# Expert rows turned on TensorE, matmul columns taken from the counts, and last gathers that wait for single sums

## The chip, the cores and the metric

One Trainium2 chip, eight cores, one program on all of them. The metric is the device time of the slowest core in microseconds, lower is better.

## The reference, cut to what matters

Each core holds 2048 of the 2 x 8192 tokens (D = 1024). Windowed attention, two layer norms and a feed-forward layer come first and are not touched. Then a mixture of eight experts, two per token, and a last layer norm:

```python
logits = t @ Wg.T + bg
probs = jax.nn.softmax(logits, axis=-1)
topw, topi = jax.lax.top_k(probs, K)                  # K = 2, E = 8
topw = topw / jnp.sum(topw, axis=-1, keepdims=True)
combine = jnp.sum(jax.nn.one_hot(topi, E) * topw[..., None], axis=1)
def body(acc, packed):
    w1e, w2e, ce = packed
    gate, up = jnp.split(t @ w1e.T, 2, axis=-1)       # each 1024 wide
    return (acc + ce[:, None] * ((silu(gate) * up) @ w2e.T), None)
out, _ = jax.lax.scan(body, jnp.zeros_like(t), (w1, w2, combine.T))
x = layernorm(x + out)
```

## The kernel before

The routed rows are scattered to a table `xs` in HBM with room for CAP = 640 rows per expert (there is a separate path for more). For each expert the 640 rows are brought into SBUF with D on the partitions: for the first expert by plain loads and transposes on TensorE, for the others by one transposing DMA on SyncE's queue. Gate and up are 16 units of 2 x 8 matmuls with 320 columns each (two halves of the 640 rows); ScalarE takes the Silu and VectorE multiplies. The second product makes five tiles of 128 rows, ScalarE evicts the left 512 columns, VectorE the right, and SyncE's queue, which is in order, stores the tile to a table `os`. Weights (12 MB in HBM per expert, cast on the way) go into two buffers, loaded on GpSimd's queue as the buffer's earlier reader passes. During the last expert the results of the first seven are gathered and summed by VectorE (32 sums); then the last expert's results are gathered and summed, squared by ScalarE, scaled and stored.

Of the kernel before, what the change touches and what calls it, by code (L numbers as in the profile page):

```python
# [158 lines left out]
class Core:  # L159
# [36 lines left out]
    def memory(self):  # L196
# [32 lines left out]
        self.cnt8 = put("cnt8", [128, 16], I32)  # L229
# [7 lines left out]
        self.shiftc = put("shiftc", [128, 1], F32)  # L237

# [42 lines left out]
        self.u2 = put("u2", [128, 2, D], F32, rows)  # L281
        self.og = put("og", [128, NOG, D], BF16, ring)
# [50 lines left out]
    def banks(self):  # L333
        nc = self.nc

        def banks(*wanted):
            with ExitStack() as ctx:
                return [ctx.enter_context(nc.psum_tensor(n, [128, c], d)) for n, c, d in wanted]


        self.pyt, self.ps0, self.ps1, self.pv, self.pl = banks(
            ("pyt", 1024, BF16), ("ps0", 1024, F32), ("ps1", 1024, F32), ("pv", 1024, F32), ("pl", 512, F32))
        self.ps = (self.ps0, self.ps1)

        found = banks(("pyt_f", 1024, BF16), ("ps_f", 1024, F32), ("pr0", 512, F32), ("pr1", 512, F32))
        self.pr = found[2:4]
        self.plg, self.ppo = self.pl[:, 0:8], self.pl[:, 8:16]

        six = [(f"p{n}{i}", 512, F32) for i in range(3) for n in "gu"]
        found = banks(*six, ("pob0", 512, F32), ("pob1", 512, F32))  # L350
        self.pgu, self.pob = [found[2 * i:2 * i + 2] for i in range(3)], found[6:8]

        self.px = banks(*[(n + "_x", c, d) for n, c, d in six], ("px0", 1024, BF16), ("px1", 1024, BF16))[6:8]

    def semaphores(self):
# [18 lines left out]
        self.first_turned = sem("first_turned")  # L374
# [10 lines left out]
        self.first_even = sem("first_even")  # L385
# [3 lines left out]
        self.done_even = sem("done_even")  # L389
# [23 lines left out]
        self.first_odd = sem("first_odd")  # L413
# [4 lines left out]
        self.centred = sem("centred")  # L418
        self.done_odd = sem("done_odd")
# [19 lines left out]
        self.d_first = [sem(f"d_fr{i}") for i in range(NST)]  # L439
        self.d_xt = [sem(f"d_xt{i}") for i in range(2)]  # L440
# [142 lines left out]

def tensor_experts(k):
    pe = k.nc.tensor
    for st in range(NST):
        pe.wait_ge(k.d_first[st], 16)
        if st >= 2:
            pe.wait_ge(k.first_odd if st % 2 else k.first_even, st // 2)
        for kc in range(FC):  # L590
            ins = pe.transpose(k.px[st % 2][:, 128 * kc:128 * kc + 128], first_row(k, st)[:, 128 * kc:128 * kc + 128],
                               k.idb[:])
        ins.then_inc(k.first_turned, 1)
    pe.wait_ge(k.first_even, (NST + 1) // 2)
    pe.wait_ge(k.first_odd, NST // 2)
    for e in range(NE):
        b = e % 2
        if e:
            pe.wait_ge(k.d_xt[b], 16 * ((e + 1) // 2))
        for h in range(2):  # L600
            for g in range(FC):
# [5 lines left out]
                for hu, ps in enumerate(k.pgu[u % 3]):  # L607
                    for kc in range(FC):
                        at = 256 * kc + 128 * hu
                        ins = pe.matmul(ps[:, 0:HALF], k.e1[b][:, g, at:at + 128],  # L610
                                        k.xt[:, b, kc, HALF * h:HALF * h + HALF], start=(kc == 0), stop=(kc == FC - 1))
                ins.then_inc(k.gated, 1)
        for st in range(NST):
# [4 lines left out]
            if st == HALF // 128:  # L618
                pe.wait_ge(k.acted, 16 * e + 16)
            for nb in range(2):  # L620
                if n:
                    pe.wait_ge(k.out_right if nb else k.out_left, n)
                for jc in range(FC):
                    ins = pe.matmul(k.pob[nb][:], k.a[:, jc, 128 * st:128 * st + 128],  # L624
                                    k.e2[b][:, jc, 512 * nb:512 * nb + 512], start=(jc == 0), stop=(jc == FC - 1))
# [3 lines left out]
def first_row(k, st):  # L629

    return bass.AP(k.a, 1024 * st, [[FC * CAP, 128], [1, D]])
# [64 lines left out]
def scalar_experts(k):  # L696
    act = k.nc.scalar
    for st in range(0, NST, 2):
        act.wait_ge(k.first_turned, st + 1)
        act.activation(k.xt[:, 0, :, 128 * st:128 * st + 128], bass.AP(k.px[0], 0, [[1024, 128], [128, FC], [1, 128]]),  # L700
                       AF.Copy, bias=0.0, scale=1.0).then_inc(k.first_even, 1)
    for e in range(NE):
        for u in range(16 * e, 16 * e + 16):
            act.wait_ge(k.gated, u + 1)
            if u >= 3:
                act.wait_ge(k.acted, u - 2)
            act.activation(k.sg[:, u % 3, :], k.pgu[u % 3][0][:, 0:HALF], AF.Silu, bias=0.0, scale=1.0  # L707
                           ).then_inc(k.silued, 1)
        for n in range(NST * e, NST * e + NST):
# [3 lines left out]
            act.activation(k.osb[:, n % 3, 0:512], k.pob[0][:], AF.Copy, bias=0.0, scale=1.0).then_inc(k.out_left, 1)  # L713

# [3 lines left out]
def vector_front(k):  # L718
# [25 lines left out]
    v.tensor_copy(k.cnt8[0:1, 0:8], k.pl[0:1, 0:8]).then_inc(k.counts, 1)  # L744
    v.max(k.v8[0:1, 0, :], k.pl[0:1, 0:8]).then_inc(k.counts, 1)
    v.wait_ge(k.counts, 2)
    v.tensor_copy(k.cnt8[0:1, 8:9], k.v8[0:1, 0, 0:1]).then_inc(k.counts, 1)

# [193 lines left out]
def vector_experts(k):  # L942
    v = k.nc.vector
    for st in range(1, NST, 2):
        v.wait_ge(k.first_turned, st + 1)
        v.tensor_copy(k.xt[:, 0, :, 128 * st:128 * st + 128],
                      bass.AP(k.px[1], 0, [[1024, 128], [128, FC], [1, 128]])).then_inc(k.first_odd, 1)
    vector_split(k, v)
    row = 0
    for e in range(NE):  # L950
        for u in range(16 * e, 16 * e + 16):
            v.wait_ge(k.silued, u + 1)
            if e and u == 16 * e:
                v.wait_ge(k.expert_out, 2 * NST * e)
            h, g = divmod(u % 16, FC)
            v.tensor_mul(k.a[:, g, HALF * h:HALF * h + HALF], k.sg[:, u % 3, :], k.pgu[u % 3][1][:, 0:HALF]  # L956
                         ).then_inc(k.acted, 1)
# [17 lines left out]
    for g, (t0, t1) in enumerate(GROUPS):  # L975
        for t in range(t0, t1):
# [4 lines left out]
            v.wait_ge(k.total, t + 1)  # L981
            v.tensor_scalar_mul(k.stats[:, t, 0:1], k.stats[:, t, 0:1], -1.0 / D).then_inc(k.centred, 1)
            for q in finished(g, t):
                vector_finish(k, v, q)
    for t in range(*GROUPS[-1]):
        vector_finish(k, v, t)


def vector_sum(k, v, i):
# [3 lines left out]
    if i == 0:  # L993
        v.wait_ge(k.d_back, 16 * SPILL)
# [21 lines left out]
def finished(g, t):  # L1016

    if not g:
        return []
    (t0, t1), (q0, q1) = GROUPS[g], GROUPS[g - 1]  # L1020
    return [q for q in range(q0, q1) if (q - q0) * (t1 - t0) // (q1 - q0) == t - t0]


def scalar_end(k):
    act = k.nc.scalar
    for g, (t0, t1) in enumerate(GROUPS):
        for t in range(t0, t1):
            act.wait_ge(k.centred, t + 1)
            act.activation(k.sq[:, t, :], k.u(t), AF.Square, bias=k.stats[:, t, 0:1], scale=1.0,
                           accum_out=k.stats[:, t, 1:2]).then_inc(k.squared, 1)  # L1030
            for q in finished(g, t):
                scalar_finish(k, act, q)
    for t in range(*GROUPS[-1]):
        scalar_finish(k, act, t)


def scalar_finish(k, act, t):
    if t % 2 == 0:
        x = k.u(t)
        act.wait_ge(k.scale_step, 3 * group_of(t) + 3)  # L1040
        act.activation(x, x, AF.Identity, bias=k.shift[:, t:t + 1], scale=k.inv[:, t:t + 1]).then_inc(k.done_even, 1)
# [140 lines left out]
def gpsimd_experts(k):  # L1182
    g = k.nc.gpsimd

    for st in range(NST):
        g.wait_ge(k.d_first[st], 16)
    for b in range(FC + 2):
        load_block(k, g, 1, b)
    for e in range(NE):
        if e == NE - 1:  # L1190
            gpsimd_sums(k, g)
        if e == 1:
            for t in range(SPILL):
# [10 lines left out]
    g.wait_ge(k.summed, 2 * NT)  # L1204
    for t in range(8):
        gather_last(k, g, t)
    for i, (t0, t1) in enumerate(GROUPS):
        gpsimd_scales(k, g, i, t0, t1)
        for t in range(min(t0 + 8, NT) if i else 8, min(t1 + 8, NT)):
            gather_last(k, g, t)  # L1210


def gpsimd_sums(k, g):
# [4 lines left out]
    for i in range(2 * NT):  # L1218
# [3 lines left out]
        if 1 <= i <= 15:  # L1222
            g.wait_ge(k.gated, 16 * (NE - 1) + i)
# [9 lines left out]
def gpsimd_scales(k, g, i, t0, t1):  # L1233
# [82 lines left out]
def sync_experts(k):  # L1316
# [240 lines left out]
def build():  # L1557
# [13 lines left out]
    sync_end(k)  # L1571
    return k.nc
# [82 lines left out]
```

## Time and profile before

| what | value |
|---|---|
| time before, median of 3 runs | 1275.86 us (1262.83 to 1378.68) |
| the profiled execution's own time | 1263.39 us |
| its span (slowest core; all cores 1243.3 to 1262.2) | 1262.2 us |
| TensorE matmul / weight load busy | 1035.4 us (82%) / 562.2 us (45%) |
| VectorE / ScalarE / GpSimd busy | 496.1 / 438.9 / 333.3 us |
| chain that ended last: TensorE, DMA, issue, VectorE, SyncE's queue | 52%, 16%, 9%, 8%, 5% |
| software DMA queue / hardware DMA queue, share of 16 engines' span | 67.0% / 15.7% |

The profile is of one execution, and the span is that of its slowest core. Busy time of the engines overlaps, so the shares are not parts of a sum; the chain, followed back from the last instruction, is. Lines named L610 and so on are those of the kernel printed above.

### The profile page before, as it was taken

To read this page: it belongs to the slowest core of one execution; us is meant where nothing else is said; L and a number is where in the kernel's file an instruction comes from. 1 tells how busy PE (TensorE), PEld (TensorE's weight loads), DVE (VectorE), ACT (ScalarE), POOL (GpSimd) and SP (SyncE) were. 2 spreads that over 40 slices of the span, in tenths; PEclk is the share of its full clock that TensorE was granted. 3 is DMA by queue.
4 is the path that set the end of the run, shared out by engine and by line. 5 is a ranking of instruction groups with operands and counts; after the bars stand their busy time and mean duration, and the time that the engine had idled before them with its cause. 6 is when DMAs were issued, how large, how long until landed. Compare 5 with 4: busy or idle time off the path is not lost.

```text
span 1262.2 us, 20083 instructions; the slowest of 8 cores (1243.3 to 1262.2 us)
## 1 busy us (share of the span) xinstructions
PE 1035.4 (82%) x6947; PEld 562.2 (45%) x7040; DVE 496.1 (39%) x1138; ACT 438.9 (35%) x581; POOL 333.3 (26%) x516
## 2 busy tenths in 40 slices
PE   5766889968889889998999439993999999999810
PEld 2443434424444344444444227561756657565400
DVE  2463221736336654366316612220222222224775
ACT  5775640146651376613431111110111112121126
POOL 2231340414313343234431221110101011003664
PEclk9887999979899999999999759996999999999965
DMA  9997999999964999559948269998989889832437
GB/s 185 190 159 146 159 162 251 208 239 174 176 116 85 192 138 171 103 93 178 180 83 170 67 124 177 185 215 170 168 174 170 177 170 171 171 70 87 138 94 281
DMA packets 114379, 200.96 MB, mean 159 GB/s; under 512 B 45522, under 2 KB 53842, under 8 KB 112224
## 3 DMA queue, kind: packets, MB, share of 16 engines
q0 software_dynamic: 58768, 142.79, 67.0%
q1 hardware_dynamic: 55504, 56.79, 15.7%
q8 instruction: 61, 1.00, 0.3%
q14 instruction: 46, 0.38, 0.1%
HBM read 262.86 MB, written 40.89 MB: 241 GB/s over the span
## 4 chain that ended last, share of the span: by engine, by line
PE 52%; DMA 16%; issue 9%; DVE 8%; SPq 5%; POOL 4%; ACT 4%; another core or an unknown queue 1%; DVEq 0%; POOLq 0%; ACTq 0%
PE pr L501 13%; PE pg L610 9%; PE pu L610 9%; PE pob L624 9%; PE pr L517 6%; DMA w1s<-W1p 6%; SPq L1328 5%; DMA w2s<-W2p 3%; PE ps L477 2%; DMA kqp<-x0f 2%; PE pv L536 2%; DMA og<-os,rowi 1%; DMA x0s<-x 1%; POOL inv L1144 1%; ACT ep L662 1%
## 5 line engine op out<-in xcount | busy, mean ns | idle before, releaser
L501 PE MATMUL pr<-yt,w1s 128*128 128x512 bf16 x851 | 215.6, 396 | 38.2 <-DMA w1s<-W1p 21.8
L517 PE MATMUL pr<-w2s,h 128*128 128x512 bf16 x996 | 226.8, 381 | 2.8 <-DMA w2s<-W2p 0.9
L517 PEld LDWEIGHTS pr<-w2s,h 128*128 128x128 bf16 x1024 | 97.6, 98 | 116.6 <-issue 6.5
L501 PEld LDWEIGHTS pr<-yt,w1s 128*128 128x128 bf16 x888 | 81.6, 101 | 145.2 <-issue 69.8
L956 DVE TENSOR_TENSOR a<-sg,pu 128x320 bf16<-128x320 bf16 x128 | 62.3, 486 | 196.6 <-ACT sg L707 196.6
L707 ACT ACTIVATE sg<-pg 128x320 bf16<-128x320 f32 x128 | 55.9, 437 | 240.1 <-PE pu L610 240.1
L647 ACT ACTIVATE h<-pr,b1s 128x512 bf16<-128x512 f32 x128 | 87.7, 685 | 114.8 <-PE pr L501 114.8
L662 ACT ACTIVATE e<-ps,shiftc 128x1024 bf16<-128x1024 f32 x105 | 116.7, 1111 | 31.4 <-PE ps L477 30.2
L764 DVE TENSOR_TENSOR e<-e,msk 128x512 bf16<-128x512 bf16 (+1 forms) x105 | 38.7, 370 | 174.3 <-ACT e L662 174.2
L1162 POOL DMA_DIRECT2D w1s<-W1p x111 | 63.6, 574 | 138.6 <-PE pr L501 111.0
L624 PE MATMUL pob<-e2b,a 128*128 128x512 bf16 x312 | 70.8, 385 | 24.6 <-ACT osb L713 20.7
L610 PE MATMUL pg<-xt,e1b 128*128 128x320 bf16 x512 | 80.8, 301 | 2.7 <-DVE a L956 2.7
L610 PE MATMUL pg<-xt,e1a 128*128 128x320 bf16 x512 | 81.7, 303 | 1.5 <-ACT xt L700 1.5
L610 PE MATMUL pu<-xt,e1a 128*128 128x320 bf16 x512 | 81.1, 302 | 0.0
L610 PE MATMUL pu<-xt,e1b 128*128 128x320 bf16 x512 | 80.9, 301 | 0.0
L968 DVE CAST osb<-pob 128x512 bf16<-128x512 f32 x40 | 27.6, 691 | 118.7 <-PE pob L624 95.7
L624 PE MATMUL pob<-e2a,a 128*128 128x512 bf16 x312 | 68.8, 379 | 1.2 <-ACT osb L713 0.7
L713 ACT ACTIVATE osb<-pob 128x512 bf16<-128x512 f32 x40 | 23.9, 597 | 130.5 <-PE pob L624 93.2
L662 ACT ACTIVATE ep<-ps,shiftc 128x1024 bf16<-128x1024 f32 x55 | 58.5, 1113 | 16.6 <-PE ps L477 15.6
L610 PEld LDWEIGHTS pg<-xt,e1a 128*128 128x128 bf16 x512 | 50.7, 99 | 22.6 <-issue 1.7
L610 PEld LDWEIGHTS pg<-xt,e1b 128*128 128x128 bf16 x512 | 50.2, 98 | 23.6 <-issue 3.3
L624 PEld LDWEIGHTS pob<-e2b,a 128*128 128x128 bf16 x320 | 31.5, 99 | 63.2 <-issue 28.0
(138 smaller groups left out, 1252.7 us busy)
## 6 DMA issues: line engine op xcount, KB each, us to landing
w1s<-W1p POOLq DMA_DIRECT2D x111, 256.0 KB, 9.0
e1a<-w1tt POOLq DMA_DIRECT2D x32, 512.0 KB, 12.6
e1b<-w1tt POOLq DMA_DIRECT2D x32, 512.0 KB, 14.1
xs<-ub SPq DMA_DIRECT2D x4, 2560.0 KB, 52.8
os<-osb SPq DMA_DIRECT2D x40, 256.0 KB, 4.9
x0s<-x SPq DMA_DIRECT2D x18, 512.0 KB, 9.2
w2s<-W2p POOLq DMA_DIRECT2D x16, 512.0 KB, 20.4
x0s<-b POOLq DMA_DIRECT2D x16, 512.0 KB, 10.4
```

The costliest lines, as they stand in the source:

```text
L501: ins = pe.matmul(k.pr[q % 2][:], w1[:, 128 * kc:128 * kc + 128], k.yt[:, kc, :], start=(kc == 0), stop=(kc == FC - 1))
L517: ins = pe.matmul(k.pr[d % 2][:], k.h[:, jc, 128 * j:128 * j + 128], k.w2s[:, jc, 512 * nb:512 * nb + 512], start=(jc == 0), stop=(jc == 31))
L610: ins = pe.matmul(ps[:, 0:HALF], k.e1[b][:, g, at:at + 128], k.xt[:, b, kc, HALF * h:HALF * h + HALF], start=(kc == 0), stop=(kc == FC - 1))
L624: ins = pe.matmul(k.pob[nb][:], k.a[:, jc, 128 * st:128 * st + 128], k.e2[b][:, jc, 512 * nb:512 * nb + 512], start=(jc == 0), stop=(jc == ...
L647: act.activation(k.h[:, m, :], k.pr[m % 2][:], AF.Relu, bias=k.b1s[:, m:m + 1], scale=1.0).then_inc(k.hidden, 1)
L662: act.activation(e[:, place, :], ps[:], AF.Exp, bias=k.shiftc[:, 0:1], scale=1.0).then_inc(k.exped, 1)
L707: act.activation(k.sg[:, u % 3, :], k.pgu[u % 3][0][:, 0:HALF], AF.Silu, bias=0.0, scale=1.0).then_inc(k.silued, 1)
L764: v.tensor_mul(ap, ap, mk).then_inc(k.masked, 1)
L956: v.tensor_mul(k.a[:, g, HALF * h:HALF * h + HALF], k.sg[:, u % 3, :], k.pgu[u % 3][1][:, 0:HALF]).then_inc(k.acted, 1)
L968: v.tensor_copy(k.osb[:, n % 3, 512:1024], k.pob[1][:]).then_inc(k.out_right, 1)
L1162: g.dma_start(out=k.w1(n), in_=bass.AP(k.W1p.tensor, (n % 32) * 128 * 1024, [[1024, 128], [1, 1024]])).then_inc(k.d_w1[W1_AT[n][0]], 16)
L1328: sp.dma_start_transpose(out=k.xt[:, (e + 1) % 2, :, :], in_=bass.AP(k.xs.tensor, (e + 1) * CAP * D, [[D, CAP], [1, D]])).then_inc(k.d_xt[ ...
```

## The change

- The rows of every expert are loaded plainly in five tiles (a ring of four, `xrow`) and turned by TensorE transposes between units of the expert before; ScalarE and VectorE copy the tiles to `xt` in turn. The transposing DMA is gone. Tiles 0, 1 and 3, 4 hold every second row of the first 512, tile 2 the rows from 512 on, so that both halves hold about half of the rows that are there.
- The number of columns of gate and up (all but the first three units), and of the third tile's second product, is read from the expert's count into a register of TensorE. VectorE works these numbers out of the counts.
- In the last expert ScalarE evicts both halves of each tile. The gathers of the sums wait for fewer units, the last gathers wait for the single sum that frees their buffer, and the mean is no longer divided in a step of its own before the square. Finished tiles are scaled later and shared out anew: ten by VectorE, six by ScalarE.
- Spilled tiles are read back in two parts (four with the second expert, two with the seventh), and a Silu on one column stands ahead of ScalarE's part.

```diff
         self.e2 = (put("e2a", [128, FC, D], BF16, ring + 32768), put("e2b", [128, FC, D], BF16, arena + 32768))
         self.u4 = put("u4", [128, 4, D], F32, arena + 49152)
         self.u2 = put("u2", [128, 2, D], F32, rows)
+        self.xrow = put("xrow", [128, 4, D], BF16, rows)
         self.og = put("og", [128, NOG, D], BF16, ring)
         self.sq = put("sq", [128, NT, D], BF16, arena)
...
     return ins
+def tile_rows(st):
+    return ((0, 2), (256, 2), (512, 1), (1, 2), (257, 2))[st]
+def tile_cols(st):
+    return (0, 128, None, HALF, HALF + 128)[st]
+def table_tile(table, e, st):
+    row, step = tile_rows(st)
+    return bass.AP(table.tensor, (CAP * e + row) * D, [[step * D, 128], [1, D]])
+def turned_cols(k, e, st):
+    b, at = e % 2, tile_cols(st)
+    if at is None:
+        return ((k.xt[:, b, :, 256:HALF], 0, 64), (k.xt[:, b, :, HALF + 256:CAP], 64, 64))
+    return ((k.xt[:, b, :, at:at + 128], 0, 128),)
+TURNED_AT = [{1: 3, 3: 4, **{5 + 2 * i: 5 + i for i in range(NST)}}]
+TURNED_AT += [{2 + 3 * i: NST * e + NST + i for i in range(NST)} for e in range(1, NE - 1)] + [{}]
+def wait_turned(k, engine, n):
+    engine.wait_ge(k.turn_even, (n + 1) // 2)
+    if n > 1:
+        engine.wait_ge(k.turn_odd, n // 2)
 def tensor_experts(k):
     pe = k.nc.tensor
-    for st in range(NST):
-        pe.wait_ge(k.d_first[st], 16)
-        if st >= 2:
-            pe.wait_ge(k.first_odd if st % 2 else k.first_even, st // 2)
-        for kc in range(FC):
-            ins = pe.transpose(k.px[st % 2][:, 128 * kc:128 * kc + 128], first_row(k, st)[:, 128 * kc:128 * kc + 128],
-                               k.idb[:])
-        ins.then_inc(k.first_turned, 1)
-    pe.wait_ge(k.first_even, (NST + 1) // 2)
-    pe.wait_ge(k.first_odd, NST // 2)
+    for n in range(3):
+        tensor_rows(k, pe, n)
+    pe.wait_ge(k.counts, 8)
+    filled, third = pe.shape_register(0), pe.shape_register(1)
+    n_half, n_third = pe.alloc_register("n_half"), pe.alloc_register("n_third")
     for e in range(NE):
         b = e % 2
-        if e:
-            pe.wait_ge(k.d_xt[b], 16 * ((e + 1) // 2))
+        pe.reg_load(n_half, k.cnt8[0:1, 16 + e:17 + e])
+        pe.move_shape([filled], [[(1, n_half)]])
         for h in range(2):
+            if e == 0:
+                wait_turned(k, pe, 5 if h else 3)
+            elif h == 0:
+                wait_turned(k, pe, NST * (e + 1))
             for g in range(FC):
                 u = 16 * e + 8 * h + g
...
                 for hu, ps in enumerate(k.pgu[u % 3]):
                     for kc in range(FC):
                         at = 256 * kc + 128 * hu
-                        ins = pe.matmul(ps[:, 0:HALF], k.e1[b][:, g, at:at + 128],
-                                        k.xt[:, b, kc, HALF * h:HALF * h + HALF], start=(kc == 0), stop=(kc == FC - 1))
+                        x = k.xt[:, b, kc, HALF * h:HALF * h + HALF]
+                        if u < 3:
+                            ins = pe.matmul(ps[:, 0:HALF], k.e1[b][:, g, at:at + 128], x,
+                                            start=(kc == 0), stop=(kc == FC - 1))
+                        else:
+                            ins = pe.matmul(ps[:, 0:HALF].shape_from_register(filled), k.e1[b][:, g, at:at + 128],
+                                            x.shape_from_register(filled), start=(kc == 0), stop=(kc == FC - 1))
                 ins.then_inc(k.gated, 1)
+                if u % 16 in TURNED_AT[e]:
+                    if e:
+                        pe.wait_ge(k.out_left, NST * e)
+                        pe.wait_ge(k.out_right, NST * e)
+                    tensor_rows(k, pe, TURNED_AT[e][u % 16])
+        pe.reg_load(n_third, k.cnt8[0:1, 24 + e:25 + e])
+        pe.move_shape([third], [[(1, n_third)]])
         for st in range(NST):
             n = NST * e + st
             if st == 0:
                 pe.wait_ge(k.d_e[b][FC // 2], 32 * (e // 2 + 1))
                 pe.wait_ge(k.acted, 16 * e + 8)
-            if st == HALF // 128:
+                if e + 1 < NE:
+                    wait_turned(k, pe, NST * (e + 2))
+            if st == 2:
                 pe.wait_ge(k.acted, 16 * e + 16)
             for nb in range(2):
                 if n:
                     pe.wait_ge(k.out_right if nb else k.out_left, n)
                 for jc in range(FC):
-                    ins = pe.matmul(k.pob[nb][:], k.a[:, jc, 128 * st:128 * st + 128],
-                                    k.e2[b][:, jc, 512 * nb:512 * nb + 512], start=(jc == 0), stop=(jc == FC - 1))
+                    w2 = k.e2[b][:, jc, 512 * nb:512 * nb + 512]
+                    rows = k.a[:, jc, 128 * st:128 * st + 128]
+                    if st == 2:
+                        ins = pe.matmul(k.pob[nb][:].shape_from_register(third), rows, w2.shape_from_register(third),
+                                        start=(jc == 0), stop=(jc == FC - 1))
+                    else:
+                        ins = pe.matmul(k.pob[nb][:], rows, w2, start=(jc == 0), stop=(jc == FC - 1))
                 ins.then_inc(k.expert_out, 1)
-def first_row(k, st):
-    return bass.AP(k.a, 1024 * st, [[FC * CAP, 128], [1, D]])
+def tensor_rows(k, pe, n):
+    pe.wait_ge(k.d_row[n % 4], 16 * (n // 4 + 1))
+    if n >= 2:
+        pe.wait_ge(k.turn_odd if n % 2 else k.turn_even, n // 2)
+    for kc in range(FC):
+        ins = pe.transpose(k.px[n % 2][:, 128 * kc:128 * kc + 128], k.xrow[:, n % 4, 128 * kc:128 * kc + 128], k.idb[:])
+    ins.then_inc(k.turned, 1)
...
 def scalar_experts(k):
     act = k.nc.scalar
-    for st in range(0, NST, 2):
-        act.wait_ge(k.first_turned, st + 1)
-        act.activation(k.xt[:, 0, :, 128 * st:128 * st + 128], bass.AP(k.px[0], 0, [[1024, 128], [128, FC], [1, 128]]),
-                       AF.Copy, bias=0.0, scale=1.0).then_inc(k.first_even, 1)
+    act.activation(k.warm[:], k.shiftc[:], AF.Silu, bias=0.0, scale=1.0)
+    scalar_rows(k, act, 0)
+    scalar_rows(k, act, 2)
     for e in range(NE):
         for u in range(16 * e, 16 * e + 16):
...
                 act.wait_ge(k.acted, u - 2)
             act.activation(k.sg[:, u % 3, :], k.pgu[u % 3][0][:, 0:HALF], AF.Silu, bias=0.0, scale=1.0
                            ).then_inc(k.silued, 1)
+            n = TURNED_AT[e].get(u % 16, 1)
+            if n % 2 == 0:
+                scalar_rows(k, act, n)
         for n in range(NST * e, NST * e + NST):
             act.wait_ge(k.expert_out, 2 * n + 1)
             if n >= 3:
                 act.wait_ge(k.d_os[n % 3], 16 * (n // 3))
             act.activation(k.osb[:, n % 3, 0:512], k.pob[0][:], AF.Copy, bias=0.0, scale=1.0).then_inc(k.out_left, 1)
+            if e == NE - 1:
+                act.wait_ge(k.expert_out, 2 * n + 2)
+                act.activation(k.osb[:, n % 3, 512:1024], k.pob[1][:], AF.Copy, bias=0.0, scale=1.0
+                               ).then_inc(k.out_right, 1)
+def scalar_rows(k, act, n):
+    act.wait_ge(k.turned, n + 1)
+    parts = turned_cols(k, *divmod(n, NST))
+    for out, at, cols in parts:
+        ins = act.activation(out, bass.AP(k.px[0], at, [[1024, 128], [128, FC], [1, cols]]), AF.Copy, bias=0.0, scale=1.0)
+    ins.then_inc(k.turn_even, 1)
...
         vector_norm2(k, v, s)
         vector_route(k, v, s)
     v.wait_ge(k.counted, 1)
-    v.tensor_copy(k.cnt8[0:1, 0:8], k.pl[0:1, 0:8]).then_inc(k.counts, 1)
+    n, cols, third = k.lgt[0:1, 0, :], k.lgt[0:1, 1, :], k.mk[0:1, 0, :]
+    v.tensor_copy(n, k.pl[0:1, 0:8]).then_inc(k.counts, 1)
     v.max(k.v8[0:1, 0, :], k.pl[0:1, 0:8]).then_inc(k.counts, 1)
     v.wait_ge(k.counts, 2)
     v.tensor_copy(k.cnt8[0:1, 8:9], k.v8[0:1, 0, 0:1]).then_inc(k.counts, 1)
+    v.tensor_scalar(cols, n, 0.5, 0.75, ALU.mult, ALU.add).then_inc(k.counts, 1)
+    v.tensor_scalar(third, n, -512.0, 512.0, ALU.add, ALU.mult).then_inc(k.counts, 1)
+    v.wait_ge(k.counts, 4)
+    v.scalar_tensor_tensor(cols, n, -256.0, cols, ALU.add, ALU.max).then_inc(k.counts, 1)
+    v.wait_ge(k.counts, 5)
+    v.tensor_scalar(k.cnt8[0:1, 24:32], third, 512.0, 1.0, ALU.min, ALU.max).then_inc(k.counts, 1)
+    v.wait_ge(k.counts, 6)
+    v.tensor_scalar(k.cnt8[0:1, 16:24], cols, float(HALF), 1.0, ALU.min, ALU.max).then_inc(k.counts, 1)
...
     vector_split(k, v)
     row = 0
...
             if e and u == 16 * e:
                 v.wait_ge(k.expert_out, 2 * NST * e)
             h, g = divmod(u % 16, FC)
-            v.tensor_mul(k.a[:, g, HALF * h:HALF * h + HALF], k.sg[:, u % 3, :], k.pgu[u % 3][1][:, 0:HALF]
-                         ).then_inc(k.acted, 1)
+            for at, c0, c1 in (((384, 0, 256), (HALF, 256, HALF)) if h else ((0, 0, HALF),)):
+                ins = v.tensor_mul(k.a[:, g, at:at + c1 - c0], k.sg[:, u % 3, c0:c1], k.pgu[u % 3][1][:, c0:c1])
+            ins.then_inc(k.acted, 1)
+            n = TURNED_AT[e].get(u % 16, 0)
+            if n % 2:
+                vector_rows(k, v, n)
             if e == NE - 1:
                 vector_sum(k, v, row)
                 row += 1
-        for n in range(NST * e, NST * e + NST):
-            if e == NE - 1:
-                vector_sum(k, v, row)
-                row += 1
-            v.wait_ge(k.expert_out, 2 * n + 2)
-            if n >= 3:
-                v.wait_ge(k.d_os[n % 3], 16 * (n // 3))
-            v.tensor_copy(k.osb[:, n % 3, 512:1024], k.pob[1][:]).then_inc(k.out_right, 1)
-            if e == NE - 1:
-                vector_sum(k, v, row)
-                row += 1
+        if e < NE - 1:
+            for n in range(NST * e, NST * e + NST):
+                v.wait_ge(k.expert_out, 2 * n + 2)
+                if n >= 3:
+                    v.wait_ge(k.d_os[n % 3], 16 * (n // 3))
+                v.tensor_copy(k.osb[:, n % 3, 512:1024], k.pob[1][:]).then_inc(k.out_right, 1)
     while row < 2 * NT:
...
             v.wait_ge(k.d_og[t // 2], 96)
             v.scalar_tensor_tensor(x, k.og[:, t, :], k.wlast[:, t:t + 1], x, ALU.mult, ALU.add,
                                    accum_out=k.stats[:, t, 0:1]).then_inc(k.total, 1)
-            v.wait_ge(k.total, t + 1)
-            v.tensor_scalar_mul(k.stats[:, t, 0:1], k.stats[:, t, 0:1], -1.0 / D).then_inc(k.centred, 1)
-            for q in finished(g, t):
+            for q in FINISHED.get(t, ()):
                 vector_finish(k, v, q)
-    for t in range(*GROUPS[-1]):
-        vector_finish(k, v, t)
+def vector_rows(k, v, n):
+    v.wait_ge(k.turned, n + 1)
+    parts = turned_cols(k, *divmod(n, NST))
+    for out, at, cols in parts:
+        ins = v.tensor_copy(out, bass.AP(k.px[1], at, [[1024, 128], [128, FC], [1, cols]]))
+    ins.then_inc(k.turn_odd, 1)
 def vector_sum(k, v, i):
     t, q = divmod(i, 2)
     x = k.u(t)
-    if i == 0:
-        v.wait_ge(k.d_back, 16 * SPILL)
+    if i in (0, 8):
+        v.wait_ge(k.d_back, 16 * (SPILL if i else 4))
     v.wait_ge(k.d_og[t % 8], 32 * (t // 8 + 1))
     if q:
...
     return next(g for g, (t0, t1) in enumerate(GROUPS) if t0 <= t < t1)
-def finished(g, t):
-    if not g:
-        return []
-    (t0, t1), (q0, q1) = GROUPS[g], GROUPS[g - 1]
-    return [q for q in range(q0, q1) if (q - q0) * (t1 - t0) // (q1 - q0) == t - t0]
+FINISHED = {6: (0, 1), 7: (2, 3), 10: (4, 5), 11: (6, 7), 14: (8, 9), 15: (10, 11, 12, 13, 14, 15)}
+BY_VECTOR = (1, 2, 3, 5, 7, 9, 10, 11, 13, 15)
+BY_SCALAR = (0, 4, 6, 8, 12, 14)
 def scalar_end(k):
     act = k.nc.scalar
     for g, (t0, t1) in enumerate(GROUPS):
...
+            act.wait_ge(k.total, t + 1)
+            act.activation(k.sq[:, t, :], k.u(t), AF.Square, bias=k.stats[:, t, 0:1], scale=-float(D),
                            accum_out=k.stats[:, t, 1:2]).then_inc(k.squared, 1)
-            for q in finished(g, t):
+            for q in FINISHED.get(t, ()):
                 scalar_finish(k, act, q)
-    for t in range(*GROUPS[-1]):
-        scalar_finish(k, act, t)
 def scalar_finish(k, act, t):
-    if t % 2 == 0:
+    if t in BY_SCALAR:
         x = k.u(t)
-        act.wait_ge(k.scale_step, 3 * group_of(t) + 3)
-        act.activation(x, x, AF.Identity, bias=k.shift[:, t:t + 1], scale=k.inv[:, t:t + 1]).then_inc(k.done_even, 1)
+        act.wait_ge(k.scale_step, 4 * group_of(t) + 4)
+        act.activation(x, x, AF.Identity, bias=k.shift[:, t:t + 1], scale=k.inv[:, t:t + 1]).then_inc(k.done_scalar, 1)
...
 def gpsimd_experts(k):
     g = k.nc.gpsimd
-    for st in range(NST):
-        g.wait_ge(k.d_first[st], 16)
+    for st in range(4):
+        g.wait_ge(k.d_row[st], 16)
     for b in range(FC + 2):
         load_block(k, g, 1, b)
     for e in range(NE):
         if e == NE - 1:
             gpsimd_sums(k, g)
         if e == 1:
-            for t in range(SPILL):
+            for t in range(4):
+                g.dma_start(out=k.u(t), in_=spilled(k, t)).then_inc(k.d_back, 16)
+        if e == NE - 2:
+            g.wait_ge(k.turned, NST * NE)
+            for t in range(4, SPILL):
                 g.dma_start(out=k.u(t), in_=spilled(k, t)).then_inc(k.d_back, 16)
         if e + 2 < NE:
...
                 load_block(k, g, e + 2, b)
     for q in range(3):
         g.wait_ge(k.d_os[q], 16 * len(range(q, NST * NE, 3)))
-    g.wait_ge(k.summed, 2 * NT)
-    for t in range(8):
-        gather_last(k, g, t)
     for i, (t0, t1) in enumerate(GROUPS):
+        for t in range(*((0, 9), (9, 13), (13, NT))[i] if i < 3 else (0, 0)):
+            g.wait_ge(k.summed, NT + t + 1)
+            gather_last(k, g, t)
         gpsimd_scales(k, g, i, t0, t1)
-        for t in range(min(t0 + 8, NT) if i else 8, min(t1 + 8, NT)):
-            gather_last(k, g, t)
...
         if i >= NOG:
             g.wait_ge(k.summed, i - NOG + 1)
-        if 1 <= i <= 15:
-            g.wait_ge(k.gated, 16 * (NE - 1) + i)
+        if 2 <= i <= 15:
+            g.wait_ge(k.gated, 16 * (NE - 1) + 2 * i // 3)
         n = (NE - 1) * CAP
...
     n = t1 - t0
     col = lambda at: bass.AP(k.stats, 2 * t0 + at, [[2 * NT, 128], [2, n]])
     g.wait_ge(k.squared, t1)
-    g.tensor_scalar(k.var4[:, 0:n], col(1), 1.0 / D, EPS, ALU.mult, ALU.add).then_inc(k.scale_step, 1)
-    g.wait_ge(k.scale_step, 3 * i + 1)
+    g.tensor_scalar(k.var4[:, 0:n], col(1), 1.0 / D ** 3, EPS, ALU.mult, ALU.add).then_inc(k.scale_step, 1)
+    g.tensor_scalar_mul(k.shift[:, t0:t1], col(0), -1.0 / D).then_inc(k.scale_step, 1)
+    g.wait_ge(k.scale_step, 4 * i + 1)
     g.tensor_tensor(k.inv[:, t0:t1], k.var4[:, 0:n], k.half[:, 0:n], ALU.pow).then_inc(k.scale_step, 1)
-    g.wait_ge(k.scale_step, 3 * i + 2)
-    g.wait_ge(k.centred, t1)
-    g.tensor_mul(k.shift[:, t0:t1], col(0), k.inv[:, t0:t1]).then_inc(k.scale_step, 1)
+    g.wait_ge(k.scale_step, 4 * i + 3)
+    g.tensor_mul(k.shift[:, t0:t1], k.shift[:, t0:t1], k.inv[:, t0:t1]).then_inc(k.scale_step, 1)
...
     for r in range(2):
         for q in range(2):
             sp.wait_ge(k.d_scat[r][q], 16 * (NT // 2))
-    for st in range(NST):
-        sp.dma_start(out=first_row(k, st), in_=bass.AP(k.xs.tensor, 128 * st * D, [[D, 128], [1, D]])
-                     ).then_inc(k.d_first[st], 16)
+    for n in range(NST):
+        sync_rows(k, sp, n)
     for e in range(NE):
         if e + 1 < NE:
-            if e:
-                sp.wait_ge(k.gated, 16 * e)
-            sp.dma_start_transpose(out=k.xt[:, (e + 1) % 2, :, :], in_=bass.AP(
-                k.xs.tensor, (e + 1) * CAP * D, [[D, CAP], [1, D]])).then_inc(k.d_xt[(e + 1) % 2], 16)
+            for n in range(NST * (e + 1), NST * (e + 2)):
+                sync_rows(k, sp, n)
         for n in range(NST * e, NST * e + NST):
             sp.wait_ge(k.out_left, n + 1)
             sp.wait_ge(k.out_right, n + 1)
-            sp.dma_start(out=bass.AP(k.os.tensor, 128 * n * D, [[D, 128], [1, D]]), in_=k.osb[:, n % 3, :]
-                         ).then_inc(k.d_os[n % 3], 16)
+            sp.dma_start(out=table_tile(k.os, e, n % NST), in_=k.osb[:, n % 3, :]).then_inc(k.d_os[n % 3], 16)
+def sync_rows(k, sp, n):
+    if n >= 4:
+        sp.wait_ge(k.turned, n - 3)
+    sp.dma_start(out=k.xrow[:, n % 4, :], in_=table_tile(k.xs, *divmod(n, NST))).then_inc(k.d_row[n % 4], 16)
 def sync_end(k):
     sp = k.nc.sync
-    order = [q for g, (t0, t1) in enumerate(GROUPS) for t in range(t0, t1) for q in finished(g, t)]
-    for t in [*order, *range(*GROUPS[-1])]:
-        if t % 2:
-            sp.wait_ge(k.done_odd, t // 2 + 1)
+    for t in range(NT):
+        if t in BY_VECTOR:
+            sp.wait_ge(k.done_vector, BY_VECTOR.index(t) + 1)
         else:
-            sp.wait_ge(k.done_even, t // 2 + 1)
+            sp.wait_ge(k.done_scalar, BY_SCALAR.index(t) + 1)
         sp.dma_start(out=bass.AP(k.out.tensor, 128 * t * D, [[D, 128], [1, D]]), in_=k.u(t)
                      ).then_inc(k.d_out, 16)
...
```

## Rows read from the trace of the kernel before

**Rows 1.** Chain that ended last: start us, us, engine, what, count.

```profile
809.67 63.81 SPq L1328
...
917.69 10.74 PE pob L624 x49
928.48 6.42 PE pob L624 x29
...
969.73 10.74 PE pob L624 x49
```

**Rows 2.** Groups of instructions from 690 us on: line, engine, shapes, busy us, mean ns, idle before.

```profile
L624 PE MATMUL pob<-e2b,a 128*128 128x512 bf16 x312 | 70.8, 385 | 24.6 <-ACT osb L713 20.7 <-DVE osb L968 3.4
...
L610 PEld LDWEIGHTS pu<-xt,e1b 128*128 128x128 bf16 x512 | 50.4, 98 | 20.2
...
L1029 ACT ACTIVATE sq<-x0s,stats 128x1024 bf16<-128x1024 f32 x10 | 11.4, 1140 | 4.3 <-DVE stats L982 4.3
```

**Rows 3.** Timeline of the end: start us, us, engine, line, operation, idle before and releaser.

```profile
1214.42 0.99 POOL L1177 DMA_INDIRECT og<-os,rowlast  x1 [6.34 <-DVE x0s L998]
```

More of the change, by code:

```diff
@@ L228, in memory @@
         self.rt8 = put("rt8", [128, 3, NE], F32)
-        self.cnt8 = put("cnt8", [128, 16], I32)
+        self.cnt8 = put("cnt8", [128, 32], I32)
         self.ovs = put("ovs", [128, 3, NT * 2], F32)
@@ L237, in memory @@
         self.shiftc = put("shiftc", [128, 1], F32)
+        self.warm = put("warm", [128, 1], F32)
         arena = self.at
@@ L373, in semaphores @@
         self.counted = sem("counted")
-        self.first_turned = sem("first_turned")
+        self.turned = sem("turned")
         self.gated = sem("gated")
@@ L384, in semaphores @@
         self.second_weight = sem("second_weight")
-        self.first_even = sem("first_even")
+        self.turn_even = sem("turn_even")
         self.silued = sem("silued")
@@ L388, in semaphores @@
         self.squared = sem("squared")
-        self.done_even = sem("done_even")
+        self.done_scalar = sem("done_scalar")
         self.set = sem("set")
@@ L412, in semaphores @@
         self.split = sem("split")
-        self.first_odd = sem("first_odd")
+        self.turn_odd = sem("turn_odd")
         self.acted = sem("acted")
@@ L417, in semaphores @@
         self.total = sem("total")
-        self.centred = sem("centred")
-        self.done_odd = sem("done_odd")
+        self.done_vector = sem("done_vector")
         self.var1, self.inv1 = sem("var1"), sem("inv1")
@@ L438, in semaphores @@
         self.d_e = [[sem(f"d_e{b}_{g}") for g in range(FC // 2 + 1)] for b in range(2)]
-        self.d_first = [sem(f"d_fr{i}") for i in range(NST)]
-        self.d_xt = [sem(f"d_xt{i}") for i in range(2)]
+        self.d_row = [sem(f"d_row{i}") for i in range(4)]
         self.d_os = [sem(f"d_os{i}") for i in range(3)]
@@ L943, in vector_experts @@
     v = k.nc.vector
[L944 to L947, printed above, removed]
+    vector_rows(k, v, 1)
     vector_split(k, v)
@@ L1001, in vector_finish @@
 def vector_finish(k, v, t):
-    if t % 2:
+    if t in BY_VECTOR:
         x = k.u(t)
-        v.wait_ge(k.scale_step, 3 * group_of(t) + 3)
-        v.tensor_scalar(x, x, k.stats[:, t, 0:1], k.inv[:, t:t + 1], ALU.add, ALU.mult).then_inc(k.done_odd, 1)
+        v.wait_ge(k.scale_step, 4 * group_of(t) + 4)
+        v.tensor_scalar(x, x, k.inv[:, t:t + 1], k.shift[:, t:t + 1], ALU.mult, ALU.add).then_inc(k.done_vector, 1)
 GROUPS = ((0, 4), (4, 8), (8, 12), (12, 14), (14, 16))
@@ L1027, in scalar_end @@
         for t in range(t0, t1):
-            act.wait_ge(k.centred, t + 1)
-            act.activation(k.sq[:, t, :], k.u(t), AF.Square, bias=k.stats[:, t, 0:1], scale=1.0,
+            act.wait_ge(k.total, t + 1)
+            act.activation(k.sq[:, t, :], k.u(t), AF.Square, bias=k.stats[:, t, 0:1], scale=-float(D),
                            accum_out=k.stats[:, t, 1:2]).then_inc(k.squared, 1)
-            for q in finished(g, t):
+            for q in FINISHED.get(t, ()):
                 scalar_finish(k, act, q)
-    for t in range(*GROUPS[-1]):
-        scalar_finish(k, act, t)
 def scalar_finish(k, act, t):
-    if t % 2 == 0:
+    if t in BY_SCALAR:
         x = k.u(t)
-        act.wait_ge(k.scale_step, 3 * group_of(t) + 3)
-        act.activation(x, x, AF.Identity, bias=k.shift[:, t:t + 1], scale=k.inv[:, t:t + 1]).then_inc(k.done_even, 1)
+        act.wait_ge(k.scale_step, 4 * group_of(t) + 4)
+        act.activation(x, x, AF.Identity, bias=k.shift[:, t:t + 1], scale=k.inv[:, t:t + 1]).then_inc(k.done_scalar, 1)
 def gpsimd_front(k):
@@ L1332, in sync_experts @@
             sp.wait_ge(k.out_right, n + 1)
-            sp.dma_start(out=bass.AP(k.os.tensor, 128 * n * D, [[D, 128], [1, D]]), in_=k.osb[:, n % 3, :]
-                         ).then_inc(k.d_os[n % 3], 16)
+            sp.dma_start(out=table_tile(k.os, e, n % NST), in_=k.osb[:, n % 3, :]).then_inc(k.d_os[n % 3], 16)
[3 more added lines that the diff above has]
+    sp.dma_start(out=k.xrow[:, n % 4, :], in_=table_tile(k.xs, *divmod(n, NST))).then_inc(k.d_row[n % 4], 16)
 def sync_end(k):
     sp = k.nc.sync
-    order = [q for g, (t0, t1) in enumerate(GROUPS) for t in range(t0, t1) for q in finished(g, t)]
-    for t in [*order, *range(*GROUPS[-1])]:
-        if t % 2:
-            sp.wait_ge(k.done_odd, t // 2 + 1)
+    for t in range(NT):
+        if t in BY_VECTOR:
+            sp.wait_ge(k.done_vector, BY_VECTOR.index(t) + 1)
         else:
-            sp.wait_ge(k.done_even, t // 2 + 1)
+            sp.wait_ge(k.done_scalar, BY_SCALAR.index(t) + 1)
         sp.dma_start(out=bass.AP(k.out.tensor, 128 * t * D, [[D, 128], [1, D]]), in_=k.u(t)
@@ L1571, in build @@
     sync_end(k)
+    mybir.codegen_inst_isa_subclasses(k.nc)
     return k.nc
```

## The prediction

> Through the eight experts TensorE bounds the kernel: from one expert's second product to the next pass 969.73 − 917.69 = 52.04 us, of which that product takes 10.74 + 6.42 = 17.16 us, so 256 first-product matmuls of 320 columns take 34.9 us, 136 ns each [rows 1]. One break stands out: the transposing load on SyncE's queue holds 63.81 us [rows 1], the stores of results queue behind it, and TensorE idles 20.7 us before a second product, waiting for ScalarE's eviction [rows 2].
>
> With 4096 places over eight experts the mean count is 512, so about 260 columns instead of 320 are left on average. In proportion that is 111 ns a matmul, still above the 98 ns of a weight load [rows 2], and saves 6.4 us an expert; the shortened third tile saves about 1 us more. Five row tiles turned on TensorE are 40 transposes, at 98 ns of weight load 4 us, and two register reads cost perhaps 1 us. Net 2 to 2.5 us an expert, 16 us for seven; the eighth is bounded by VectorE's sums. Without the transposing load the 21 us break goes. The start gains about 2 us (three tiles needed, not five).
>
> The end: before, the last gathers wait for all sums and issue at 1214.42, 47.8 us before the end of the span at 1262.2 [rows 3]. Now they wait for single sums, so the 6.3 us gap ahead of them closes, and sums start denser. ScalarE's sixteen squares of 1.14 us [rows 2] plus read-outs and finishes then set about 35 us. I take 16 us from here.
>
> Sum: 16 + 21 + 2 + 16 = 55 us off an execution of 1263, so 1208; a little given back to the weight stream, which now has less time per expert: 1211 us, range 1188 to 1242. Strongest other way: matmuls whose size comes from a register cannot overlap their weight loads, so 256 x 98 ns add up to 25 us an expert less what the columns save, and the time is about 1370 us. Faster 0.87, within 2% 0.07, slower 0.06.

## The result and the profile after

| | before | changed |
|---|---|---|
| all runs, median (lowest to highest) | 1327.27 us (1262.83 to 1389.33) | 1310.07 us (1302.51 to 1363.13) |
| the profiled execution's own time | 1263.39 us | 1303.06 us |
| its span, slowest core (all cores) | 1262.2 us (1243.3 to 1262.2) | 1302.0 us (1269.5 to 1302.0) |
| TensorE matmul busy | 1035.4 us (82%) | 1020.7 us (78%) |
| chain that ended last: TensorE, DMA | 52%, 16% | 48%, 25% |

The change made the kernel slower: ratio 1.0301, 95% interval 1.0158 to 1.0444. (Some executions of both kernels were disturbed, with the cores of one die at a lower clock; the ratio leaves them out, the medians of all runs do not, which is why these point the other way.) TensorE works 15 us less and the kernel takes 40 us more.

The waits of TensorE from 760 us on, that is from the first expert to the end, say where the time is (engine, line, waited for: us in total, times, longest):

```profile
PE px L694 <- DMA xrow<-xs: 73.2, 6, 16.8
PE pob L684 <- ACT osb L780: 17.1, 7, 7.0
```

The second line answers to the 20.7 us of [rows 2]: that one break is gone, the longest wait for an eviction is now 7.0 us. The first is new: once in each of six experts, the second to the seventh, the transposes wait for a plain load of rows, 12 us on average. The other cores show the same, 66.0 us on core 0 and 72.1 us on core 5. (The 83 us of the expectations below count 10 us more, which TensorE waits for rows ahead of the first expert; the kernel before has 11 us there.) In the chain that ended last (start us, us, engine, what, count) it stands where [rows 1] had one second product follow the next every 52 us:

```profile
795.73 13.06 DMA xrow<-xs
...
860.46 19.48 DMA xrow<-xs
...
926.25 14.91 DMA xrow<-xs
...
986.34 16.08 DMA xrow<-xs
...
1055.17 16.45 DMA xrow<-xs
...
1117.44 16.29 DMA xrow<-xs
```

The timeline around one of them (start us, us, engine, line, operation, idle before and releaser):

```profile
859.31 1.05 POOL L1256 DMA_DIRECT2D e2b<-w2r  x2 [17.16 <-PE pob L684]
859.37 0.94 PE L655 MATMUL pu<-xt,e1a 128*128 128x0 bf16 x8
860.14 0.94 PE L655 MATMUL pg<-xt,e1a 128*128 128x0 bf16 x8
...
860.46 21.13 SPq L1427 DMA_DIRECT2D xrow<-xs  x5
...
862.46 0.94 PE L655 MATMUL pu<-xt,e1a 128*128 128x0 bf16 x8
...
880.18 1.01 PE L694 MATMUL px<-idb,xrow 128*128 128x128 bf16 x8 [16.78 <-DMA xrow<-xs]
...
880.98 1.71 PE L655 MATMUL pg<-xt,e1a 128*128 128x0 bf16 x8
...
882.49 1.71 PE L655 MATMUL pu<-xt,e1a 128*128 128x0 bf16 x8
```

GpSimd issues the second-product weights of a later expert (2 x 1 MB as they land, twice that in HBM) at 859.31. SyncE's queue issues the row loads at 860.46, when the last store of the expert before is off. TensorE wants the first tile at about 863.4, after three units, and gets it at 880.18. In the other five experts the loads are issued 3.1 to 5.2 us before TensorE starts to wait. In the same stretch, 855 to 875 us, the DMA view by queue has (packets, MB, share of the 16 engines' time):

```profile
q0 software_dynamic: 511, 2.70, 86.0%
q1 hardware_dynamic: 548, 0.99, 15.9%
```

The weights take 86% of the engines' time, rows and stores together 16%. And the table by stretches (sum of the stretch, busy us of each engine and instructions, then granted TensorE clock, DMA share, GB/s) shows a second cost of the wait:

```profile
860.00:864.00 4.00, 3.40 (x36) 3.14 (x33) 0.97 (x2) 1.31 (x3) 0.36 (x1) 1.00 1.01 197
864.00:880.00 16.00, 0.00 (x0) 0.00 (x0) 0.49 (x1) 0.00 (x0) 0.00 (x0) 0.63 0.99 168
880.00:884.50 4.50, 4.32 (x27) 3.67 (x28) 0.69 (x1) 0.15 (x1) 0.00 (x0) 0.50 0.59 168
884.50:905.00 20.50, 20.50 (x223) 20.24 (x222) 7.54 (x22) 7.06 (x14) 3.69 (x7) 0.98 0.52 97
```

After 16 us without a matmul the granted clock is 0.50 (1.2 GHz) when work starts again; eight matmuls of this expert then start 1.51 us apart (880.98 to 882.49) where they had started 0.77 us apart (859.37 to 860.14).

From each core's timeline, medians of the eight cores of the profiled execution, with those of the three experiments below:

| kernel | first unit of the first expert to first unit of the last | from there to the end |
|---|---|---|
| before | 390.6 us | 120.2 us |
| changed | 436.9 us | 107.8 us |
| row loads ahead of the stores | 364.2 us | 105.5 us |
| weights held back for the rows | 370.9 us | 105.2 us |
| row loads ahead, full columns | 384.8 us | 112.5 us |

So the end gained 12 us and the experts lost 46 us.

### The profile page after: what moved, and what is told of

Same layout as the page of the kernel before. It is cut to its first block, busy times and chain, and to the rows that moved or that the text cites. A ratio compares the mean times of both kernels' runs of the same rounds, so it can differ in the third digit from the quotient of the medians.

```text
span 1302.0 us, 21125 instructions; the slowest of 8 cores (1269.5 to 1302.0 us)
## 1 busy us (share of the span) xinstructions
PE 1020.7 (78%) x7320; PEld 577.8 (44%) x7336; DVE 508.0 (39%) x1210; ACT 456.7 (35%) x606; POOL 335.2 (26%) x521
## 4 chain that ended last, share of the span: by engine, by line
PE 48%; DMA 25%; issue 9%; DVE 7%; POOL 5%; ACT 4%; another core or an unknown queue 1%; DVEq 0%; SPq 0%; POOLq 0%; ACTq 0%
PE pr L503 12%; PE pg L655 8%; DMA xrow<-xs 8%; PE pu L655 8%; PE pr L519 6%; PE pob L684 6%; DMA w1s<-W1p 5%; DMA os<-osb 4%; DMA w2s<-W2p 3%; PE ps L479 2%; PE pv L538 2%; PE px L694 2%; DMA vtp<-x0v 2%; ACT ep L726 1%
## 5 line engine op out<-in xcount | busy, mean ns | idle before, releaser
L519 PE MATMUL pr<-w2s,h 128*128 128x512 bf16 x1024 | 230.4, 382 | 1.8 <-DMA w2s<-W2p 1.8
L1045 DVE TENSOR_TENSOR a<-sg,pu 128x256 bf16<-128x256 bf16 (+1 forms) x192 | 66.4, 374 | 213.1 <-ACT sg L771 212.3
L694 PE MATMUL px<-idb,xrow 128*128 128x128 bf16 x320 | 28.0, 239 | 83.9 <-DMA xrow<-xs 83.4
L655 PE MATMUL pg<-xt,e1b 128*128 128x0 bf16 x512 | 69.8, 281 | 5.4 <-DVE a L1045 4.1
L684 PE MATMUL pob<-e2b,a 128*128 128x512 bf16 x256 | 62.8, 406 | 11.8 <-ACT osb L780 11.8
L655 PE MATMUL pg<-xt,e1a 128*128 128x0 bf16 x488 | 71.8, 293 | 0.0
L655 PE MATMUL pu<-xt,e1a 128*128 128x0 bf16 x488 | 70.3, 288 | 0.0
L655 PE MATMUL pu<-xt,e1b 128*128 128x0 bf16 x512 | 68.7, 278 | 0.7 <-issue 0.7
L684 PE MATMUL pob<-e2a,a 128*128 128x512 bf16 x256 | 60.3, 394 | 5.5 <-ACT osb L780 5.4
L694 PEld LDWEIGHTS px<-idb,xrow 128*128 128x128 bf16 x320 | 23.5, 107 | 86.9 <-issue 85.7
```

The lines of the kernel that those rows point to most:

```text
L519: ins = pe.matmul(k.pr[d % 2][:], k.h[:, jc, 128 * j:128 * j + 128], k.w2s[:, jc, 512 * nb:512 * nb + 512], start=(jc == 0), stop=(jc == 31))
L655: ins = pe.matmul(ps[:, 0:HALF].shape_from_register(filled), k.e1[b][:, g, at:at + 128], x.shape_from_register(filled), start=(kc == 0), s ...
L684: ins = pe.matmul(k.pob[nb][:], rows, w2, start=(jc == 0), stop=(jc == FC - 1))
L694: ins = pe.transpose(k.px[n % 2][:, 128 * kc:128 * kc + 128], k.xrow[:, n % 4, 128 * kc:128 * kc + 128], k.idb[:])
L1045: ins = v.tensor_mul(k.a[:, g, at:at + c1 - c0], k.sg[:, u % 3, c0:c1], k.pgu[u % 3][1][:, c0:c1])
```

## The experiments

Theory: the row loads stand in SyncE's queue behind the stores of the expert before, are wanted three units later, and land late because a burst of weights is under way. First rival: the DMA engines have no room for this pace, and the rows are only where that shows. Second rival: the loads are slow in themselves.

**Row loads ahead of the stores.** In the loop over experts on SyncE's queue:

```diff
-        if e + 1 < NE:
-            for n in range(NST * (e + 1), NST * (e + 2)):
-                sync_rows(k, sp, n)
+        for n in range(NST * (e + 1) + (4 if e else 0), min(NST * (e + 2) + 4, NST * NE)):
+            sync_rows(k, sp, n)
```

> One edit to the changed kernel: on SyncE's queue the loads of the next-but-one expert's first four row tiles stand ahead of the stores of this expert's results instead of behind them, so they can go as soon as their buffers have been turned. Theory (row loads issued too late, at the end of an expert, landing a median of 16 us later, so that TensorE waits 83 us for them over seven experts): the wait of the transposes for row loads falls from 83 us to under 15 us, and the time falls by 65 to 85 us, to 1215 to 1240 us, 2 to 4% below the kernel before. Rival (the DMA engines have no room for the faster pace, and late rows are only where that shows): the wait moves to the weights or the stores, and the time stays at 1285 us or more.

Measured: 1216.7 and 1219.0 us, beside 1254.8 to 1272.1 us of the kernel before on the same chip. Two more executions, 1239.5 and 1334.9 us, are left out; the first of them is still below the kernel before. TensorE's longest waits from 760 us on, where rows no longer appear:

```profile
PE pob L684 <- ACT osb L780: 20.0, 5, 5.7
PE pg L655 <- DVE a L1045: 4.6, 1, 4.6
PE pob L681 <- DVE osb L1058: 3.6, 4, 1.1
PE pob L681 <- ACT osb L784: 0.7, 1, 0.7
```

Its DMA issues (KB each, median us to landing):

```profile
e1a<-w1tt POOLq DMA_DIRECT2D x32, 512.0 KB, 23.0
...
xrow<-xs SPq DMA_DIRECT2D x40, 256.0 KB, 10.0
```

The wait for rows fell from 73.2 us to none, and the stage of the experts from 436.9 to 364.2 us, by 72.7 us; both came out as the theory had them. The rows still take 10.0 us to land, but nobody waits for that; the first-product weights now land in 23.0 us (13.0 in the changed kernel), and no wait for them shows. The first rival falls as it was put: the DMA engines had room for the pace of the kernel before, and the time did not stay at 1285 us. Its mechanism shows in what is left, though, the 20.0 us of waits for evictions. The timeline has one of them:

```profile
899.00 3.61 PE L684 MATMUL pob<-e2a,a 128*128 128x512 bf16 x16
...
907.21 0.60 ACT L780 ACTIVATE osb<-pob 128x512 bf16<-128x512 f32 x1 [8.50 <-DMA os<-osb]
...
907.95 5.56 PE L684 MATMUL pob<-e2a,a 128*128 128x512 bf16 x16 [5.34 <-ACT osb L780]
```

ScalarE waits 8.50 us for a store to free its buffer, TensorE waits 5.34 us for ScalarE, and then takes 5.56 us for sixteen matmuls that took 3.61 us before. The table by stretches gives the DMA engines as busy throughout these experts (a share of 1.02 from 798 to 953 us, so all of the time), and the granted clock behind the wait as 0.51:

```profile
798.00:953.00 155.00, 141.68 (x1128) 102.44 (x1134) 39.58 (x95) 37.88 (x73) 17.93 (x34) 0.96 1.02 197
908.00:912.00 4.00, 4.00 (x10) 1.47 (x12) 0.26 (x1) 0.32 (x1) 0.00 (x0) 0.51 1.04 210
```

So the engines had little room left beyond that pace. That the weights hold the stores up, as they held the rows up, is likely, but no run here tests it.

**Weights held back for the rows.** Ahead of GpSimd's loads of second-product weights:

```diff
                 if b == FC:
                     g.wait_ge(k.expert_out, 2 * NST * (e + 1))
+                    for n in range(NST * (e + 2), NST * (e + 2) + 4):
+                        g.wait_ge(k.d_row[n % 4], 16 * (n // 4 + 1))
```

> One edit to the changed kernel: row loads are issued where they were, at the end of an expert, but GpSimd issues the two loads of second-product weights, which go at the same moment, only when the four row tiles have landed. Theory (the rows land late because they share the DMA engines with that burst of weights): rows land in 4 to 7 us instead of 16, the wait of the transposes falls from 83 us to 15 to 35 us, and the time falls by 40 to 65 us, to 1240 to 1265 us. Rival (the loads are slow in themselves, by their every-second-row form or by SyncE's queue): they still take about 16 us to land, and the time stays at 1295 us or more.

Measured: 1232.1 to 1240.3 us in four executions (a fifth, 1329.4 us, is left out), ratio to the kernel before 0.9797 (0.9701 to 0.9893). The wait for rows from 760 us on is 19.7 us, and the median landing of a row load 6.4 us instead of 16.0. Its timeline at the same place of an expert:

```profile
958.00 7.83 SPq L1429 DMA_DIRECT2D xrow<-xs  x5
...
964.74 0.69 PE L694 MATMUL px<-idb,xrow 128*128 128x128 bf16 x8 [2.27 <-DMA xrow<-xs]
...
968.00 1.05 POOL L1256 DMA_DIRECT2D e2b<-w2r  x2 [26.87 <-DMA xrow<-xs]
```

The loads are issued as late as before, yet TensorE waits 2.27 us instead of 16.78, because the weights go only at 968.00. The second rival falls: the same loads of every second row are quick when the burst is not beside them. The time fell by a little more than was expected.

**Row loads ahead, full columns.** The first edit, and the two numbers made constant:

```diff
-    v.tensor_scalar(k.cnt8[0:1, 24:32], third, 512.0, 1.0, ALU.min, ALU.max).then_inc(k.counts, 1)
+    v.tensor_scalar(k.cnt8[0:1, 24:32], third, 512.0, 512.0, ALU.min, ALU.max).then_inc(k.counts, 1)
...
-    v.tensor_scalar(k.cnt8[0:1, 16:24], cols, float(HALF), 1.0, ALU.min, ALU.max).then_inc(k.counts, 1)
+    v.tensor_scalar(k.cnt8[0:1, 16:24], cols, float(HALF), float(HALF), ALU.min, ALU.max).then_inc(k.counts, 1)
```

> The kernel with the early row loads, and in it the two column numbers worked out to be 320 and 512 whatever the counts, so that all matmuls are of full size, still with their size from a register. If TensorE bounds the experts once the wait for rows is gone, this takes 25 to 50 us longer than the kernel with the early row loads alone, by the columns saved. If the weight stream bounds them, the two are within 10 us of each other, and the columns bring nothing.

Measured: 1242.2 to 1253.0 us, ratio to the kernel before 0.9856 (0.9753 to 0.996); that is 23 to 36 us above the kernel with the early row loads. That is the low end of what was expected if TensorE bounds the experts. Between the first units of the first and the last expert it takes 384.8 us, 20.6 us more, so there the columns are worth 2.9 us an expert; the last expert and the end take 7.0 us more. With full columns the waits for evictions are all but gone. On core 4, the core of the 20.0 us above, they are

```profile
PE pob L684 <- ACT osb L780: 0.7, 2, 0.4
```

So the counted columns saved TensorE more work than the 20.6 us, and part of what they saved was waited away. The timeline of this kernel at full size, size from a register, with one tile turned in between:

```profile
992.68 1.25 PE L655 MATMUL pg<-xt,e1a 128*128 128x0 bf16 x8
...
993.77 1.25 PE L655 MATMUL pu<-xt,e1a 128*128 128x0 bf16 x8
994.86 0.61 PE L694 MATMUL px<-idb,xrow 128*128 128x128 bf16 x8
...
995.30 1.25 PE L655 MATMUL pg<-xt,e1a 128*128 128x0 bf16 x8
```

Eight matmuls of 320 columns start 1.09 us apart, 136 ns each as in the kernel before, so a size from a register costs nothing that shows; a turned tile costs 0.44 us (994.86 to 995.30).

## Why the prediction was wrong

The forecast was 1211 us, from 55 us of gains; the kernel became 3% slower (1303 us in the profiled execution, 1263 before). The main cause of the measured outcome: in each of six experts TensorE stops for a load of rows that was issued only 3 to 5 us before it is wanted, 73.2 us in all on the slowest core. With the next row loads put ahead of the stores on SyncE's queue that wait is gone and the kernel takes 1217 to 1219 us, 36 to 55 us below the kernel before on the same chip.

**The step that failed.** The forecast priced the turned rows as 40 transposes on TensorE and left out the loads that feed them. It took the removal of the transposing load as pure gain. But that load and the new ones have the same place in SyncE's queue, behind the stores of the expert before; only the time at which they are wanted moved. The transposing load of the next expert's rows had a whole expert, 52 us, to land; a median of 20.7 us was early enough. The new loads are issued at that same moment and wanted three units later, 3 to 5 us after the issue (in one expert issued at 860.46 and wanted at 863.4), and they landed a median of 16.0 us after their issue: sooner than the load that they replace, and too late. The DMA issues of the kernel before and of the changed one (median us to landing at the end):

```profile
xt<-xs SPq DMA_TRANSPOSE x7, 20.7
...
xrow<-xs SPq DMA_DIRECT2D x40, 256.0 KB, 16.0
```

To see it, follow each transfer from its place in the queue to its first reader, in both kernels.

**Why they land so late.** At the same moment GpSimd issues two loads of second-product weights. With those held back until the rows had landed, the rows landed in 6.4 us, the wait was 19.7 us and the kernel took 1232 to 1240 us, with the row loads no earlier. So both are shown: the place in the queue makes the wait possible, the burst of weights makes most of its length. In 20 us around one such wait, the two queues moved nearly the same number of packets (511 of weights, 5.3 KB on average, and 548 of rows and stores, 1.8 KB) but the weights took 86.0% of the engines' time and the others 15.9%. The Trainium skill, "DMA: Bandwidth & Descriptors", section "Queues, rings and completion order", says that each DMA engine goes round the queues it has work for, one packet at a time; the nearly equal counts agree with that, if what the profile counts as a packet is one in the page's sense, which no run here shows. The queue with the larger packets would then get most of the time.

**A cost on top.** After one such wait of 16 us the granted clock is 0.50, and eight matmuls start 1.51 us apart instead of 0.77 until it is back.

**The 21 us break** of TensorE behind the transposing load: right, it went; the longest wait for an eviction is 7.0 us.

**Net 2 to 2.5 us an expert from columns less transposes:** right in sign, too large, and mainly for another reason than the columns. With the row loads put ahead of the stores, full columns in place of counted ones cost 20.6 us over seven experts, so the columns bring 2.9 us an expert, not 7.4, and 0.7 after the transposes. TensorE's own work fell by nearly what was forecast. On the slowest core of that kernel, core 4, eight matmuls start 0.85, 1.09, 0.81, 0.73, 1.09, 0.75 and 1.09 us apart in the first seven experts, where full columns take 1.09. With 32 such groups in an expert (26 in the first, which begins with three full units) that is 5.3 us an expert on average (6.4 forecast). The third tile's second product takes 1.4 to 1.7 us instead of 3.5 in four of the seven: 1.1 us an expert (1 forecast). These are 45 us of work on that core, yet its seven experts are only 19.3 us shorter than with full columns (365.0 against 384.3). It waits 20.0 us for evictions whose buffers wait for stores, against 0.7 us with full columns, and after such a wait the granted clock is 0.51 and sixteen matmuls take 5.56 us instead of 3.61. The forecast had allowed 3 us in all for what is given back to the DMA stream; that term was far too small.

The forecast turned the mean of 512 rows into 260 columns. The experts are filled unevenly, and the timeline of that core has eight matmuls of one expert 1.09 us apart, the rate of all 320 columns, and those of another 0.74 us apart:

```profile
842.10 1.25 PE L655 MATMUL pg<-xt,e1b 128*128 128x0 bf16 x8
...
843.19 1.25 PE L655 MATMUL pu<-xt,e1b 128*128 128x0 bf16 x8
...
928.62 0.90 PE L655 MATMUL pu<-xt,e1b 128*128 128x0 bf16 x8
...
929.36 0.90 PE L655 MATMUL pg<-xt,e1b 128*128 128x0 bf16 x8
```

Beyond 512 rows each further row adds a whole column to each half, below 512 half a column, so an uneven filling costs more than its mean: here about 1 us an expert, the 6.4 less the 5.3. The transposes were oversized in turn: 0.44 us a tile and 2.2 us an expert, not 4. The 98 ns of a weight load are its duration, not the distance to the next one.

**Two gained at the start,** three row tiles being needed before the first unit instead of five: from the start of the last scatter on the chain to the first unit 18.8 us before (733.66 to 752.47) and 14.5 us after (726.37 to 740.84), each on its slowest core, so 4.

**Sixteen gained at the end,** the last gathers waiting for single sums instead of all: 12 were, by the medians of the cores (120.2 to 107.8 us from the last expert's first unit), and 15 with the row loads put ahead of the stores (105.5 us). On core 0 of the changed kernel the timeline has

```profile
1224.56 7.84 DVE L1089 SCALAR_TENSOR_TENSOR x0s<-og,wmain,x0s 128x1024 f32<-128x1024 bf16 x6 [0.46 <-DMA og<-os,rowi]
1226.91 1.20 POOL L1265 DMA_INDIRECT og<-os,rowlast  x1 [1.90 <-issue]
...
1232.32 1.28 DVE L1066 SCALAR_TENSOR_TENSOR u<-og,wlast,u 128x1024 f32<-128x1024 bf16 x1
```

The last gathers go while the sums still run, and VectorE passes to the last expert's results without a gap. On core 7, the slowest, TensorE ended the last expert later, the gathers went at 1253.30, and VectorE stood 12.5 us; there the stretch took 118.3 us. Why that core was late, with waits that the profile gives to nothing it knows, was not followed up.

**The parts together.** With the row loads put ahead of the stores the experts gained 26 us (390.6 to 364.2 us from the first unit of the first expert to that of the last, some 20 of them the break), the end 15 and the start 4 on the cores above: 45 us off 1263, and 1217 to 1219 us were measured. So without the late rows the forecast of 1211 us would have been near, with its terms of other sizes.

**The rival named in the forecast,** matmuls of a register's size that cannot overlap their weight loads, did not happen: at 320 columns they run at 136 ns, as with a fixed size, and in a lightly filled expert eight start 0.73 us apart, 91 ns each, less than the 98 ns that a weight load is recorded with. The forecast looked for its risk in the new kind of instruction; it lay in the date of an old one.

## What to carry to other kernels

When a transfer is replaced by another in the same place of a queue, compare when its first reader wants it, not only what it costs: here the reader moved an expert ahead and the load did not. A small load with a near deadline should not be issued beside a burst of weights; give it a lead of one stage, or hold the burst back until it has landed. Before pricing sizes that come from data, work out the cost of an uneven filling, not that of the mean, and look for the next limit behind the work that is saved: here the waits for evictions, and the low clock after them, took more than half of it back.

## What the runs showed of the hardware that was not expected

- As the profile records them, weight loads overlap each other: one shows 98 ns in the rows, yet in the kernel with the row loads put ahead of the stores the eight of a turned tile take 0.53 us in all (timeline):

```profile
888.36 0.53 PEld L694 LDWEIGHTS px<-idb,xrow 128*128 128x128 bf16 x8
888.46 0.61 PE L694 MATMUL px<-idb,xrow 128*128 128x128 bf16 x8
```

- A matmul whose size comes from a register is shown with 0 columns (128x0) in the profile; its real size has to be read from the distance to the next.
- Reading a size into TensorE's registers between experts leaves no gap that shows: in the changed kernel a MOVE_SHAPE of 0.06 us stands in the timeline while the matmuls ahead of it still run. The forecast had allowed 1 us an expert.

```profile
855.15 3.61 PE L684 MATMUL pob<-e2b,a 128*128 128x512 bf16 x16 [0.26 <-ACT osb L780]
...
856.43 0.06 PEld L634 MOVE_SHAPE   x1
```
